# Second feed-forward products of two tiles as a seven-product block scheme, on eight cores

### What is the reference?

```python
xn = layernorm(x)                                   # without weights
# attention part: q * scan(kv, sigmoid(a)) of xn normalised to its RMS, by w_qkva (3072 x 1024)
# feed-forward part, on xn:
h = layernorm(xn, ln1_g, ln1_b)
h = bitlinear(h, w1, b1)                            # 1024 -> 4096
h = gelu(h)
h = layernorm(h, ln2_g, ln2_b)
h = bitlinear(h, w2, b2)                            # 4096 -> 1024
out = x + attention + h
# bitlinear: activations rounded to whole numbers -128..127 by the row's maximum,
# weights rounded to -1, 0, 1 by their mean absolute value, then a product, the scales and b
```

### What does the change do?

Tiles are taken in pairs, A (even) and B (odd). Of the 32 chunks of 128 that the second products sum over, 24 form a 2 x 2 block product (tiles A and B; two groups of 12 chunks; two halves of 512 outputs) that is done with seven block products for eight, by sums of the activations (S1 to S4, VectorE, for each pair) and differences of the weights (T1, T2, T4 on GpSimd, T3 on VectorE, once); the other 8 chunks are multiplied directly. Partial results are carried from PSUM bank to PSUM bank by ScalarE copies (`seed_b`, `seed_c`, `seed_e`, `keep_e`). A pair takes 7 x 12 + 4 x 8 = 116 matmuls where it took 128. TensorE's order is second(P), first(P+2) by pairs. All four PSUM tiles now serve both products. The x tile gets the attention part by a GpSimd addition before it is stored, and the four quarter results of a pair are accumulated onto the output by DMA; the kernel before did the addition in `finish`. `u1` is there once where it was there twice, the rounded tile `qx2o` is corrected in place, and x tiles go through three slots in place of four. For pairs from 3 on (`EARLY`) ScalarE rounds tile A ahead of `seed_c`, and both later first norms (`ln1_scales`) stand at the end of VectorE's cycle.

```diff
+NP = NTL // 2
+KW = 12
+EARLY = 3
+STEPS = (1, 5, 6, 2, 7, 3, 4, 8)
+STEPS_END = (1, 2, 5, 6, 7, 3, 4, 8)
...
+                def sums(P):
+
+                    for c in range((2 * KW + 7) // 8):
+                        v.wait_ge(s_qt[c], 16 * (2 * P + 2))
+                    if P >= 1:
+                        v.wait_ge(s_m2, m2(P - 1, 6))
+                    v.tensor_tensor(S1, A21, A22, A.add).then_inc(s_sum, 1)
+                    v.drain()
+                    v.tensor_tensor(S2, S1, A11, A.subtract).then_inc(s_sum, 1)
+                    v.tensor_tensor(S3, A11, A21, A.subtract).then_inc(s_sum, 1)
+                    v.drain()
+
+                def sum4(P):
+
+                    v.wait_ge(s_m2, m2(P, 1))
+                    v.tensor_tensor(S4, A12, S2, A.subtract).then_inc(s_sum, 1)
...
+                for P in range(NP):
+                    sums(P)
+                    if P == NP - 1:
+                        sum4(P)
+                        out12(P)
+                        out22(P)
+                        break
+                    a, b = 2 * P + 2, 2 * P + 3
+                    if b + 2 < NTL:
+                        ln1_quant(v, b + 2)
+                    if P == 0:
+                        sum4(P)
+                    head(a)
+                    center(a)
+                    affine(a)
+                    scales(a)
+                    if P == 0:
+                        out12(P)
+                        out22(P)
+                    if P < EARLY and a + 4 < NTL:
+                        ln1_scales(v, a + 4)
+                    head(b)
+                    center(b)
+                    quant2(a)
+                    if P >= 1:
+                        sum4(P)
+                    affine(b)
+                    if P >= 1:
+                        out12(P)
+                    scales(b)
+                    if P >= 1:
+                        out22(P)
+                    if P >= EARLY:
+                        if a + 4 < NTL:
+                            ln1_scales(v, a + 4)
+                        quant2(b)
+                    if b + 4 < NTL:
+                        ln1_scales(v, b + 4)
+                        ln1_quant(v, a + 4)
+                    if P < EARLY:
+                        quant2(b)
...
+                    keep_e(P)
+                    if P < EARLY:
+                        seed_c(P)
+                    for c in range(4):
+                        round2(n + 2, c)
+                    if P >= EARLY:
+                        seed_c(P)
+                    out11(P)
+                    seed_e(P)
+                    if P < EARLY and n + 6 < NTL:
+                        act_r1(sc, n + 6)
+                    out21(P)
+                    for c in range(4):
+                        round2(n + 3, c)
+                    if P >= EARLY and n + 6 < NTL:
+                        act_r1(sc, n + 6)
+                    if n + 4 < NTL:
+                        for c in range(4):
+                            first(n + 4, c)
+                        first(n + 5, 0)
+                        if n + 7 < NTL:
+                            act_r1(sc, n + 7)
+                        for c in range(1, 4):
+                            first(n + 5, c)
...
+                def second(P):
+                    a, b, c, e = banks(P)
+                    for step in (STEPS_END if P in (0, NP - 1) else STEPS):
...
+                        if step == 7:
+                            t.wait_ge(s_sum, 4 * P + 3)
+                            t.wait_ge(s_bc, P + 1)
+                            if P == 0:
+                                t.wait_ge(s_t3, 2)
+                            mm = product(b, S3, T3, False, True)
+                        if step == 3:
+                            t.wait_ge(s_sum, 4 * P + 4)
+                            t.wait_ge(s_bc, P + 1)
+                            product(c, S4, B22, False, False)
+                            mm = direct(c, 0, 1)
...
+                for P in range(NP):
+                    second(P)
+                    if P + 2 < NP:
+                        first(P + 2)
```

More of the change, by code:

```diff
@@ L106, in build_program @@
         s_xh = [SEM(f"s_xh{r}") for r in range(4)]
-        s_xl = [SEM(f"s_xl{r}") for r in range(4)]
+        s_xl = [SEM(f"s_xl{r}") for r in range(3)]
         s_wl = [SEM(f"s_wl{b}") for b in range(NBUF)]
@@ L149, in build_program @@
         s_m2 = SEM("s_m2")
[L150 to L154, removed]
+        s_t1 = SEM("s_t1")
+        s_t2 = SEM("s_t2")
+        s_t3 = SEM("s_t3")
+        s_t4 = SEM("s_t4")
+        s_sum = SEM("s_sum")
+        s_ab = SEM("s_ab")
+        s_bc = SEM("s_bc")
+        s_be = SEM("s_be")
+        s_ea = SEM("s_ea")
+        s_eb = SEM("s_eb")
+        s_of11 = SEM("s_of11")
+        s_of12 = SEM("s_of12")
+        s_of21 = SEM("s_of21")
+        s_of22 = SEM("s_of22")
+        s_acc11 = SEM("s_acc11")
+        s_acc12 = SEM("s_acc12")
+        s_acc21 = SEM("s_acc21")
+        s_acc22 = SEM("s_acc22")
+        s_atl = SEM("s_atl")
+        s_p2 = SEM("s_p2")
+        s_add = SEM("s_add")
         s_xo = [SEM(f"s_xo{r}") for r in range(4)]
-        s_acc = [SEM("s_acc0"), SEM("s_acc1")]
         s_g2l = SEM("s_g2l")
@@ L330, in load_x @@
                 def load_x(m):
-                    sync.dma_start(XB[:, m % 4, :], rows(x_h, m % NTL)).then_inc(s_xh[m % 4], 16)
+                    sync.dma_start(XS[m % 4], rows(x_h, m % NTL)).then_inc(s_xh[m % 4], 16)
                 for m in range(4):
@@ L667, in build_program @@
             BL2 = S("bl2", [128, H], BF16)
[L668 to L672, removed]
-            def b_gpsimd(g):
-                def store_x(n):
-                    x_ready(g, n)
-                    g.dma_start(rows(out_h, n), XB[:, n % 4, :]).then_inc(s_xo[n % 4], 16)
-                def next_x(n):
[L680 to L687, removed]
+            U2 = S("u2", [128, H], F32)
@@ new lines, in build_program @@
+            SQJ = S("sqj", [128, D], BF16)
+            ATL = S("atl", [128, D], BF16)
+            OF = S("of", [128, 512], F32)
+            PP = [stB.enter_context(nc.psum_tensor(f"pp{b}", [128, 1024], F32)) for b in range(4)]
+            EA = EAB[:, 0:512]
+            EB = EAB[:, 512:1024]
+            B11 = W2T[:, 0:KW, 0:512]
+            B12 = W2T[:, 0:KW, 512:1024]
+            B21 = W2T[:, KW:2 * KW, 0:512]
+            B22 = W2T[:, KW:2 * KW, 512:1024]
+            T1 = W2X[:, 0, :, :]
@@ new lines, in build_program, with banks @@
+            T2 = W2X[:, 1, :, :]
+            T3 = B12
+            T4 = W2X[:, 2, :, :]
+            A11 = QX2F[:, 0, 0:KW, :]
+            A12 = QX2F[:, 0, KW:2 * KW, :]
+            A21 = QX2F[:, 1, 0:KW, :]
+            A22 = QX2F[:, 1, KW:2 * KW, :]
+            S1 = SUM[:, 0, :, :]
+            S2 = SUM[:, 1, :, :]
+            S3 = A21
+            S4 = A11
+            def banks(P):
+                u = 2 * base(P + 1)
+                return PP[u][:, 0:512], PP[u][:, 512:1024], PP[u + 1][:, 0:512], PP[u + 1][:, 512:1024]
@@ new lines, in b_gpsimd, with stored, add_store @@
+            def b_gpsimd(g):
+                def stored(n):
+                    s = x_slot(n)
+                    g.wait_ge(s_xo[s], 16 if n < 4 else 16 * ((n - 4) // 3 + 2))
+                def add_store(n):
+                    s = x_slot(n)
+                    x_ready(g, n)
+                    g.wait_ge(s_l1x, n + 1)
+                    g.wait_ge(s_atl, 16 * (n + 1))
+                    if n >= 2:
+                        g.wait_ge(s_p2, n - 1)
+                    g.tensor_tensor(XS[s], XS[s], ATL[:, :], A.add).then_inc(s_add, 1)
+                    g.wait_ge(s_add, n + 1)
+                    g.dma_start(rows(out_h, n), XS[s]).then_inc(s_xo[s], 16)
+                def next_x(n):
+                    s = x_slot(n)
+                    stored(n - 3 if n >= 7 else n - 4)
+                    g.dma_start(XS[s], rows(x_h, n)).then_inc(s_xl[s], 16)
@@ L692, in rsd, with accumulate, t1 @@
                     g.tensor_tensor(RSD[:, r:r + 1], VAR[:, r:r + 1], EXPO[:, :], A.pow).then_inc(s_pow, 1)
+                def accumulate(n, half, ready, src, done):
+                    P = n // 2
+                    g.wait_ge(ready, P + 1)
+                    stored(n)
+                    g.dma_start(rows(out_h, n)[:, 512 * half:512 * (half + 1)], src, accum_op=A.add).then_inc(done, 16)
+                def t1(k):
+                    g.wait_ge(s_wsgn, 32 + k + 2)
+                    g.tensor_tensor(T1[:, k:k + 2, :], B12[:, k:k + 2, :], B11[:, k:k + 2, :],
+                                    A.subtract, saturate=False).then_inc(s_t1, 1)
@@ new lines, in t2, with t4 @@
+                def t2(k):
+                    g.wait_ge(s_wsgn, 32 + KW + k + 2)
+                    g.wait_ge(s_t1, k // 2 + 1)
+                    g.tensor_tensor(T2[:, k:k + 2, :], B22[:, k:k + 2, :], T1[:, k:k + 2, :],
+                                    A.subtract, saturate=False).then_inc(s_t2, 1)
```

(213 more changed lines are left out.)

336 lines of the change are left out of this document (188 added, 148 removed).

### Where does the old version spend its time?

How to read it: one execution, slowest core, us unless ns; L and a number is a source line. 1 busy time by engine, 2 the same in 40 slices (tenths; PEclk the granted TensorE clock), 3 DMA queues, 4 the chain that set the end, 5 groups by cost and what they waited for, 6 DMA issues and landing times.

```text
span 1314.8 us, 19862 instructions; the slowest of 8 cores (1309.4 to 1314.8 us)
## 1 busy us (share of the span) xinstructions
PE 1270.4 (97%) x6148; PEld 569.4 (43%) x6148; DVE 998.9 (76%) x1380; ACT 767.6 (58%) x1204; POOL 202.4 (15%) x262
## 2 busy tenths in 40 slices
PE   3999999998999999999999999999999999999998
PEld 2444444444434344444444444444444444444443
DVE  6876787778685777877779988788777888777664
ACT  3678677774767656545556556445556545555541
POOL 3030122101212123222222111001001001000000
PEclk9999999999999999999999999999999999999999
DMA  9999499935787445565547755555544456533335
GB/s 277 332 313 296 119 285 326 295 113 161 207 231 207 96 109 119 122 119 117 97 97 131 141 118 114 112 123 111 125 98 99 113 122 114 88 66 66 66 70 106
DMA packets 253400, 197.96 MB, mean 151 GB/s; under 512 B 211824, under 2 KB 220016, under 8 KB 253040
## 3 DMA queue, kind: packets, MB, share of 16 engines
q0 software_dynamic: 32096, 117.46, 31.6%
q1 hardware_dynamic: 221056, 78.97, 30.3%
q10 hardware_dynamic: 144, 0.26, 0.1%
HBM read 105.96 MB, written 41.42 MB: 112 GB/s over the span
## 4 chain that ended last, share of the span: by engine, by line
PE 82%; DVE 7%; DVEq 3%; issue 2%; ACT 2%; DMA 2%; POOL 1%; SPq 0%; ACTq 0%; POOLq 0%
PE pp L942 32%; PE p L972 30%; PE pa L650 16%; PE pp L938 2%; DVEq L474 1%; PE pt L612 1%; DVE ks L472 1%; PE pp L963 1%; DMA wst<-w 1%; DVE bns L375 1%; DVE u L787 1%; DVEq L377 1%; DMA xb<-x 1%; ACT qx2o L889 0%; DVE wst L436 0%
## 5 line engine op out<-in xcount | busy, mean ns | idle before, releaser
L942 PE MATMUL pp<-w1t,xf 128*128 128x512 fp8e4 x2048 | 454.8, 380 | 0.0
L972 PE MATMUL p<-w2f,qx2f 128*128 128x512 fp8e4 x1920 | 419.3, 379 | 0.0
L650 PE MATMUL pa<-xrf,wqt 128*128 128x512 bf16 x1536 | 342.1, 383 | 5.8 <-DVE ks L472 3.2
L867 ACT ACTIVATE h<-pp,st_d 128x1024 bf16<-128x1024 f32 x128 | 142.4, 1113 | 291.0 <-PE pp L942 290.1
L942 PEld LDWEIGHTS pp<-w1t,xf 128*128 128x128 f16 x2048 | 195.6, 98 | 242.4 <-issue 16.7
L972 PEld LDWEIGHTS p<-w2f,qx2f 128*128 128x128 bf16 x1920 | 187.9, 98 | 226.5
L650 PEld LDWEIGHTS pa<-xrf,wqt 128*128 128x128 bf16 x1536 | 150.3, 99 | 185.3 <-issue 14.8
L889 ACT ACTIVATE qx2o<-u,cst,st_s 128x1024 f16<-128x1024 f32 x128 | 151.2, 1228 | 86.7 <-DVEq L798 86.7
L769 DVE SCALAR_TENSOR_TENSOR u<-h,ta,g 128x1024 f32<-128x1024 bf16 (+1 forms) x95 | 153.2, 1652 | 4.2 <-ACT qx2o L889 3.6
L876 ACT ACTIVATE sqj<-h 128x1024 bf16<-128x1024 bf16 x128 | 135.3, 1057 | 18.9 <-ACT h L867 0.4
L787 DVE SCALAR_TENSOR_TENSOR u<-u,ta,bl 128x4096 f32<-128x4096 f32 x32 | 143.5, 4484 | 2.5
(11 more groups left out here) (121 smaller groups left out, 897.4 us busy)
## 6 DMA issues: line engine op xcount, KB each, us to landing
wst<-w POOLq DMA_DIRECT2D x44, 512.0 KB, 7.1
xb<-x SPq DMA_DIRECT2D x36, 512.0 KB, 8.9
w2f<-w POOLq DMA_DIRECT2D x32, 512.0 KB, 12.2
out<-xb POOLq DMA_DIRECT2D x31, 512.0 KB, 6.6
out<-outf POOLq DMA_DIRECT2D x31, 512.0 KB, 6.5
xb<-x POOLq DMA_DIRECT2D x28, 512.0 KB, 4.0
at_scr<-atb SPq DMA_DIRECT2D x16, 512.0 KB, 8.5
u<-w POOLq DMA_DIRECT2D x14, 512.0 KB, 8.0
```

Source lines behind the costliest of these rows:

```text
L650: mm = t.matmul(PS[3 * (s % 2) + q][:, :], WQT[:, 3 * j + q, c, :], XRF[:, i % 2, c, :], start=(c == 0), stop=(c == 7))
L867: sc.activation(H1[:, r, 1024 * c:1024 * (c + 1)], PP[g % 3][:, :], ACT.Gelu, scale=ST_D1[:, n:n + 1], accum_out=GT[:, r, 0, c:c + 1]).the ...
L942: mm = t.matmul(o[h], XF1H[:, r, k, :], W1T[:, k, 1024 * c + 512 * h:1024 * c + 512 * (h + 1)], start=False, stop=(k == 7))
L972: mm = t.matmul(P[:, 512 * h:512 * (h + 1)], QX2F[:, r, k, :], W2T[:, k, 512 * h:512 * (h + 1)], start=(k == 0), stop=(k == 31))
```

### What were the times without the change?

| | |
|---|---|
| time, median of 3 runs | 1318.39 us (1314.95 to 1318.58) |
| profiled execution, its own time | 1316.65 us |
| its span (slowest core; cores 1309.4 to 1314.8) | 1314.8 us |
| busy: TensorE, VectorE, ScalarE, GpSimd | 97%, 76%, 58%, 15% of the span |
| chain that ended last: TensorE, VectorE, ScalarE, DMA | 82%, 7%, 2%, 2% |
| granted TensorE clock, mean | 0.995 |

### Faster or slower?

Slower: a run takes 11.4% more time than it did.

The changed kernel takes 1467.57 us (median of 4, 1465.63 to 1471.14) where the kernel before takes 1318.06: a ratio of 1.1143, 95% interval 1.1115 to 1.1171. The profiled execution took 1471.14 us, its span on the slowest core is 1469.6 us. TensorE's busy share falls from 97% to 87%, its mean granted clock on that core from 0.995 to 0.934; the chain that ended last is 42% TensorE, 26% VectorE and 9% ScalarE, where TensorE alone had 82%.

A forecast was written before the change was run, and what follows sets the result against it. TensorE was taken as the bound, about 57.0 us a pair, with a loop through VectorE and ScalarE set against the saved matmuls. Loop 27, pairs 1 and 2 10, start 5, end 8, less 6: 44 us, 1362; expected 1360, between 1312 and 1395.

The forecast's parts named there:

- the start: Before the first pair's second products end: the start lags an estimated 5 us.
- pairs 1 and 2: A first norm also stands in these pairs' chain to the fourth sum: estimated at 10 us together.
- a loop: Later pairs: VectorE's subtraction, ahead of tile A's statistics, delays the sums TensorE needs; 2.5 us a pair, 27 over eleven.
- the fourth sum: VectorE's last sum in a pair: ready at about 49 us, 19.7 into second products; TensorE has only 14.7 us before it.
- The 12 matmuls fewer: A pair's second products: 116 matmuls for 128, 2.6 us less, at most 41 us over 16 pairs.
- The end: Last pairs: sums wait for transposes and the last store is an accumulating one; an estimated 8 us.
- pairs without the loop: Pairs that the loop does not hold up give back 6 us.
- The other side: VectorE and ScalarE stay ahead, TensorE binds at about 55 us a pair: about 1300 us; faster by over 0.3% had 0.18.

The follow-up runs named there:

- the three edits: Kernel after, with the subtraction behind tile A's maximum, EARLY 1 for 3, and DMA copies for GpSimd's weight differences: 1342.54 us, ratio 1.0189.

### Why was the prediction wrong?

The forecast was slower, 1360 us, with a range of 1312 to 1395; the kernel takes 1467.6. The direction and the main mechanism were right, three terms of the sum were far too small: of the 105 us that the sum lacked, the start makes 43.5, the later pairs 31 and pairs 1 and 2 30.

**The main cause of the slowdown, found and mis-sized.** The prediction saw a loop: VectorE subtracts the rounding constant from a first-layer tile (one on its way into the first products) ahead of tile A's statistics; ScalarE rounds that tile only after the fifth of the pair's eight first-layer chunks; so tile A's scale comes some 10 us into the second products, and TensorE waits. That is so: VectorE waits 5.14 us for that tile, and tile A's scale comes 11.6 us after the second products began (1039.97 for 1028.34). With the subtraction alone moved behind tile A's maximum the kernel takes 1407.1 us, 60.5 of the 149.5 us less (two of the runs 1397 and 1399), and a later pair 55.4 us for a mean of 62.4. The term was put at 2.5 us a pair and 27 in all; pairs 3 to 13 lose 5.3 us each, 58 in all.

Two things make the difference. The first is the clock, which had no term in the sum: behind a wait of 4.9 us the granted clock is 0.70, so that 24 matmuls take 7.50 us for 5.34. The times of the chain itself came close: the fourth sum was forecast 49 us behind the start of a pair's first products and came 49.5 behind it in one later pair; that pair took 61.7 us for the 59.5 forecast, and the slow clock makes 2.2 us. The other is a further wait for a gelu in two of the eleven pairs of the slowest core (68.9 and 66.4 us); in both ScalarE waits for transposes of the rounded tile, up to 9.8 and 7.6 us. Why those transposes were late is not settled. Over the eight cores a later pair takes 61.2 us, 4.1 more than before.

One step of the path was wrong without much effect on the length: the first wait is not the fourth sum ahead of step 3 (the block product that takes it) but ScalarE's copy between banks ahead of step 7, one step earlier, which stands behind tile A's four roundings; TensorE stands idle 12.2 us into the second products, where the prediction had it busy for 14.7.

The rival to this, that the copy's place in ScalarE's order makes the pairs long, fell: with the copy ahead of the roundings in all pairs the wait moved to the fourth sum (4.5 us in one pair, with the slow clock behind it) and the kernel took 1494.5 us.

**The start: 5 us forecast, 48.5 measured.** This step failed outright, and it is the largest part of the miss. The prediction gave the start's lag as an estimate without a row behind it and put no price on GpSimd's eighteen weight differences. They hold VectorE's instructions off: the affine step that takes 4.48 us took 12.57, a tile's four centerings, 4.87 us together, took 19.44, two roundings of weights 13.64 for 1.41. With DMA copies in the place of the differences they take 4.48, 6.74 and 1.41 us, 33 us less in all; the first pair ends 33.7 us earlier, and the kernel, by a single time, takes 31 us less than the profiled execution with the differences. The Trainium skill, "SBUF — State Buffer", section "Who interferes with whom", says that a VectorE instruction with two inputs in SBUF contends with a GpSimd instruction that reads SBUF. The trace agrees, and the wait is longer than one such instruction: the affine step took 8.1 us more beside four of 2 us each. The roundings, which read one tile, were held off as well, 12.2 us beside six differences. About 15 us of the start are left with the copies, where TensorE waits 6.4 us for a gelu and 9.2 for a copy between banks.

**Pairs 1 and 2: 10 us forecast, 39.8 measured.** The reason given, a first norm in the chain ahead of the fourth sum, holds for pair 2: with these pairs in the order of the later ones it falls from 71.6 to 61.5 us on the slowest cores, and from 67.2 to 61.5 in the mean of the eight. Pair 1 falls from 82.2 only to 77.4, and with the copies for the differences and the subtraction moved as well it still takes 77.6. There VectorE has two second norms and two first norms ahead of tile A's scale, and with the three edits it also waits 6.8 us for transposes that its sums need and tile A's norm does not; giving ScalarE another order there shifts TensorE's waits (9.7 and 8.0 us become 4.1 and 14.1) and leaves the pair's length. Which of VectorE's work and its wait makes pair 1 long was not tested.

**What held.** The 12 matmuls fewer: with the loop gone a pair takes 55.3 us, 1.8 of the 2.6 us saved, the rest being waits of 0.6 us for the fourth sum and others. The end: 8 us forecast, 8.5 measured, by the reason given but in part by luck. TensorE waits 5.7 us for a copy between banks, behind the transposes of the last tile, and from the last product to the end of the span it takes 8.7 us for 3.3; but the 8.5 also holds the some 5 us that the last two pairs save, which the prediction had in another term (6 us given back by pairs without the loop). The other side, a pair bound by TensorE at about 55 us, exists, but only with the subtraction moved, and it was priced without the start: with the subtraction moved, the late order from pair 1 on and copies for the differences together the kernel still takes 1342.5 us, a ratio of 1.0189 (1.0163 to 1.0216). On the slowest core of its profiled execution 11 pairs save 20 us, and the start (14), pair 1 (20.6), pair 2 (8.5) and the end (8.6) take about 52.

### What carries over to other kernels?

Fewer matmuls are worth only what the engines beside TensorE leave: follow one cycle of the new order round the engines, each queue in order, and compare that loop with TensorE's own time, and ask of each wait that it yields whether the clock falls with it (here 2.2 us more behind 4.9, nothing behind 0.6). A waiting instruction that sits ahead of critical work in an in-order queue (here a 0.43 us subtraction) is looked for first; moved, it gave back 60 us. Setup work on an idle GpSimd is not free while VectorE has work on a path that matters: here eighteen differences cost the start some 34 us, nearly all of their own time of about 36 us.

### What did the runs show of the hardware?

VectorE's subtraction of two fp16 tiles of 128 x 1536 took 0.96 us, 0.62 ns an element, where its f32 affine step, with two tiles as input, takes 1.09 ns (4.48 us for 4096): the sums themselves cost little, as forecast. Not expected was that an affine step on VectorE is held off through a run of GpSimd instructions, 7.89 us for four, and not for one of them, and that two roundings with one tile as input stood through six (13.64 us for 1.41). And a wait of 4.9 us cost TensorE 2.2 us more behind it (granted clock 0.70), one of 4.5 us 2.3 more (5.05 us for 2.75), while one of 0.6 us cost nothing more (1.00).
